# v projected in two column tiles without doubled tokens, scores of three chunks interleaved, round loops unrolled

**Trace summary.** The page is one execution under the profiler, slowest core; times in us unless marked ns, Lnnn a source line. Parts: engine busy times, 40 slices in busy tenths (PEclk is TensorE's granted clock), DMA queues, the critical chain, the costliest instruction groups (busy, mean ns, idle before and its releaser), DMA issues. The chain is left out here.

```text
span 505.0 us, 16211 instructions
## 1 busy us (share of the span) xinstructions
PE 460.2 (91%) x7384; PEld 357.5 (71%) x7410; DVE 209.0 (41%) x490; ACT 172.2 (34%) x360; POOL 45.9 (9%) x57
## 2 busy tenths in 40 slices
PE   6298998999998999996999999999998998898987
PEld 2298665777876777875687877788885566676766
DVE  2667366244443334443226353132236651515342
ACT  1035740325530326530227441344424214242320
POOL 1211021002010002010002010000011020202020
PEclk9699999999999989999899999999999999989999
DMA  8930000000000000000000000000000000000001
GB/s 183 252 35 1 1 1 1 3 1 5 3 3 3 3 1 4 3 3 4 3 3 3 3 3 4 3 3 3 4 1 1 0 1 2 1 0 0 0 0 64
DMA packets 9368, 7.70 MB, mean 15 GB/s; under 512 B 5712, under 2 KB 8664, under 8 KB 8920
## 3 DMA queue, kind: packets, MB, share of 16 engines
q1 hardware_dynamic: 7752, 6.10, 5.3%
q10 hardware_dynamic: 1552, 0.60, 0.6%
HBM read 5.92 MB, written 0.79 MB: 13 GB/s over the span
## 5 line engine op out<-in xcount | busy, mean ns | idle before, releaser
L142 PE MATMUL bank<-clock_feed 128*128 128x512 bf16 (+2 forms) x397 | 114.5, 363 | 22.3 <-issue 6.3
L560 ACT COPY square<-bank 128x512 f32<-128x512 f32 x72 | 41.6, 586 | 131.2 <-PE bank L300 131.1
L300 PEld LDWEIGHTS bank<-step,square 64*64 64x64 f32 x2304 | 72.5, 135 | 14.5 <-issue 14.1
L300 PE MATMUL bank<-step,square 64*64 64x64 f32 x2304 | 82.0, 221 | 0.0
L142 PEld LDWEIGHTS bank<-clock_feed 128*128 128x128 bf16 x423 | 42.0, 103 | 54.7 <-issue 25.2
L496 DVE SCALAR_TENSOR_TENSOR step<-resid,square 128x512 f32<-128x512 f32 x60 | 41.0, 691 | 88.1 <-ACT square L560 88.1
L300 PEld LDWEIGHTS bank<-resid 64*64 64x64 f32 x1920 | 61.4, 136 | 12.1 <-issue 12.1
L300 PE MATMUL bank<-resid 64*64 64x64 f32 x1920 | 69.7, 223 | 0.0
L563 ACT ACTIVATE resid<-bank 128x512 f32<-128x512 f32 x72 | 42.6, 596 | 49.7 <-PE bank L300 49.5
L341 POOL TENSOR_TENSOR probs<-expd,row_inv 128x512 f32<-128x512 f32 x24 | 24.5, 1042 | 196.5 <-DVE row_inv L337 196.5
L241 PE MATMUL bank<-yT,wT 96*96 (+1 forms) x128 | 34.1, 398 | 0.0
(11 more groups left out here) (141 smaller groups left out, 484.2 us busy)
## 6 DMA issues: line engine op xcount, KB each, us to landing
pixels<-in_x_dram SPq DMA_DIRECT2D x3, 1024.0 KB, 13.1
out_dram<-y SPq DMA_DIRECT2D x4, 192.0 KB, 1.9
w_tok<-in_L_tok_W_dram SPq DMA_DIRECT2D x1, 576.0 KB, 18.7
qkv_raw<-in_L_attn_w_qkv_dram SPq DMA_DIRECT2D x1, 432.0 KB, 19.4
qkv_raw<-in_L_ffn_W_qkv_dram SPq DMA_DIRECT2D x1, 432.0 KB
b_raw<-in_L_ffn_B_lora_dram SPq DMA_DIRECT2D x6, 48.0 KB
proj_raw<-in_L_attn_w_proj_dram SPq DMA_DIRECT2D x1, 144.0 KB, 20.0
proj_raw<-in_L_ffn_W_proj_dram SPq DMA_DIRECT2D x1, 144.0 KB
```

The costliest lines, as they stand in the source:

```text
L142: pe.matmul(spare[:, 0:columns], clock_feed[:, 0:P], clock_feed[:, 0:columns], start=True, stop=True)
L300: t = pe.matmul(dst[halves[e], n * TOKENS:(n + 1) * TOKENS], lhsT[halves[e], c, n, :], rhs_of(e, n, b, pair), start=True, stop=True)
L560: act.copy(square[:, c, :, :], blocks(bank[c][:, :])).then_inc(square_copied[c], 1)
```

**Timings so far.**

| what | value |
|---|---|
| time, median of 3 runs | 505.96 us (505.16 to 510.35) |
| span of the profiled execution | 505.0 us |
| TensorE (PE) busy | 460.2 us, 91% |
| of that `keep_clock` (L142) | 114.5 us |
| VectorE (DVE) busy | 209.0 us, 41% |
| ScalarE (ACT) busy | 172.2 us, 34% |
| GpSimd (POOL) busy | 45.9 us, 9% |
| v projection, base weights (L252), 128 records | 29.4 us |
| v projection, LoRA part (L256), 32 records | 7.8 us |
| scores (L268), 384 records | 26.1 us |

**Task.**

```python
h = tok(x)                                    # (16, 64, 192)
# layer 1 (Nystrom): q, k, v = y @ w_qkv.T, per head
S = softmax(q @ k.T / sqrt(hd))               # 64 x 64 per head and image
V = S.T / max(sum(S, -2))
for _ in range(6):
    KV = S @ V
    V = 0.25 * V @ (13*I - KV @ (15*I - KV @ (7*I - KV)))
h = h + proj(S @ V @ (S @ v))
# layer 2: qkv = y @ W_qkv.T + b_qkv + sum over the top 2 experts of 2 * gate * (y @ A.T) @ B.T
h = h + proj(softmax(q @ k.T * scale) @ v)
```

**Modification.**

- v: for each image, one matmul per partition half and weight half instead of one over both: the stationary operand is the image's 64 tokens straight from `yT` (and `loraT`), written to PSUM partitions 0 to 63 or 64 to 127, and the moving operand is the 96 columns of the weight that belong to the even or the odd heads. All four images fit in one bank of PSUM. `yT_round`, `loraT_round`, their copies and their semaphore are gone.
- v's evacuation: two ScalarE copies instead of eight in a Nystrom block; one VectorE add of 128x384 instead of two in an attention block. The v bias is laid out once, by two ScalarE copies in the first stage.
- scores: the loop over the three chunks (32 rows of the array each) is now the innermost. One feed matmul stands ahead of all, and v follows behind them; before, feed, scores of a chunk and v of an image took turns.
- the two `Fori` loops over rounds are Python loops, with constant addresses.

```diff
+        def value_columns(weights, e):
+            return weights[:, 2 * DIM:3 * DIM].rearrange("p (g e d) -> p e g d", e=2, d=HEAD)[:, e, :, :]
+
+        def project_v(pe, weights, lora_on, ahead, b):
+            tokens = bass.ds(ahead * ROUND_TOKENS + b * TOKENS, TOKENS)
+            dst = V_BANK[:, b * HALF:(b + 1) * HALF].rearrange("p (g d) -> p g d", d=HEAD)
             for kc in range(2):
-                t = pe.matmul(dst, yT_round[:, kc, b, :, :].rearrange("p r t -> p (r t)"),
-                              weights[:, kc, 2 * DIM:3 * DIM], start=(kc == 0),
-                              stop=(kc == 1 and not lora_on))
+                for e in range(2):
+                    t = pe.matmul(dst[halves[e], :, :], yT[:, kc, tokens], value_columns(weights[:, kc, :], e),
+                                  start=(kc == 0), stop=(kc == 1 and not lora_on))
             if lora_on:
-                t = pe.matmul(dst, loraT_round[:, b, :, :].rearrange("p r t -> p (r t)"),
-                              bT[:, 2 * DIM:3 * DIM], start=False, stop=True)
+                for e in range(2):
+                    t = pe.matmul(dst[halves[e], :, :], loraT[:, tokens], value_columns(bT, e), start=False, stop=True)
...
-        def scores(pe, c):
-            rows = slice(32 * c, 32 * c + 32)
+        def scores(pe):
             for slot in range(SLOTS):
                 half, image_pair = slot // 2, slot % 2
                 for image in range(2):
                     cols = slice((2 * image_pair + image) * TOKENS, (2 * image_pair + image + 1) * TOKENS)
-                    t = pe.matmul(SCORE_BANK[c][halves[image], slot * P:(slot + 1) * P],
-                                  q_round[rows, half, cols], k_round[rows, :, half, cols],
-                                  start=True, stop=True)
-            t.then_inc(scores_ready[c], 1)
+                    for c in range(GROUPS):
+                        rows = slice(32 * c, 32 * c + 32)
+                        t = pe.matmul(SCORE_BANK[c][halves[image], slot * P:(slot + 1) * P],
+                                      q_round[rows, half, cols], k_round[rows, :, half, cols],
+                                      start=True, stop=True)
+                        if slot == SLOTS - 1 and image == 1:
+                            t.then_inc(scores_ready[c], 1)
...
-            for c in range(GROUPS):
-                keep_clock(pe, SCORE_BANK[c], 1, FEED_COLUMNS)
-                scores(pe, c)
-                if c == 0 and not v_first:
-                    pe.wait_ge(tokens_ready, 3 if lora_on else 2)
-                    project_v(pe, weights, lora_on, 0)
-                if c < GROUPS - 1 or last_v:
-                    project_v(pe, weights, lora_on, c + 1)
+            keep_clock(pe, SCORE_BANK[0], 1, FEED_COLUMNS)
+            scores(pe)
+            for b in range(QUAD):
+                project_v(pe, weights, lora_on, ahead, b)
...
-                    for j in range(2):
-                        act.wait_ge(v_ready, j + 1)
-                        for image in range(2):
-                            for e in range(2):
-                                last = act.copy(
...
+                    act.wait_ge(v_ready, 1)
+                    for m in range(2):
+                        last = act.copy(gram_v[:, :, m * QUAD:(m + 1) * QUAD, TOKENS:GRAM_V]
+                                        .rearrange("p c b d -> p b c d"),
+                                        V_BANK[:, 0:QUAD * HALF]
+                                        .rearrange("p (b m c d) -> p m b c d", b=QUAD, m=2, c=GROUPS)[:, m, :, :, :])
+                    last.then_inc(v_copied, 1)
...
-            if back and front:
-                project_v(pe, wT[1], True, QUAD - 1)
...
-        def spread_tokens(act, ahead):
-            for kc in range(2):
-                act.copy(yT_round[:, kc, :, :, :], twice(yT[:, kc, :], ahead)).then_inc(tokens_ready, 1)
...
+                    act.wait_ge(v_bias_loaded, 16)
+                    for e in range(2):
+                        act.copy(v_bias[halves[e], :].rearrange("p (g d) -> p g d", d=HEAD),
+                                 v_both[halves[e], :].rearrange("p (g e d) -> p e g d", e=2, d=HEAD)[:, e, :, :])
...
-        with nc.Fori(1, ROUNDS - 1) as q:
+        for q in range(1, ROUNDS - 1):
             nystrom_block(inverse=q, softmax=q + 1, mix=q - 1)
...
-        with nc.Fori(0, ROUNDS - 1) as q:
+        for q in range(ROUNDS - 1):
             attention_block(back=q, front=q + 1)
```

More of the change, by code:

```diff
@@ L108, in vit_tower_kernel @@
         ffn_bias = sb("ffn_bias", [P, DIM])
-        v_bias = sb("v_bias", [P, DIM])
+        v_bias = sb("v_bias", [P, HALF])
         gate_bias = sb("gate_bias", [P, EXPERTS])
@@ L160, in copy_yT @@
             return last
-        yT_round = sb("yT_round", [HALF, 2, QUAD, 2, TOKENS])
-        loraT_round = sb("loraT_round", [LORA, QUAD, 2, TOKENS])
         q_round = sb("q_round", [HALF, 2, ROUND_TOKENS])
         k_round = sb("k_round", [HALF, 2, 2, ROUND_TOKENS])
-        v_flat = sb("v_flat", [P, QUAD * DIM + PAD])
-        v_round = v_flat[:, 0:QUAD * DIM].rearrange("p (b m) -> p b m", b=QUAD)
+        v_flat = sb("v_flat", [P, QUAD * HALF + PAD])
+        v_round = v_flat[:, 0:QUAD * HALF].rearrange("p (b m) -> p b m", b=QUAD)
         kv_flat = sb("kv_flat", [P, GROUPS * BLOCKS * HEAD + PAD])
@@ L185, in vit_tower_kernel @@
         kv_next = sb("kv_next", [P, GROUPS, BLOCKS, HEAD])
-        tokens_ready = sem("tokens_ready")
         q_ready, k_ready, v_ready = sem("q_ready"), sem("k_ready"), sem("v_ready")
@@ L218, in vit_tower_kernel @@
         mixedT_copied = sem("mixedT_copied")
-        round_sems = range(tokens_ready.num, mixedT_copied.num + 1)
-        Q_BANK, K_BANK, V_BANK = (bank[5], bank[6]), (bank[3], bank[4]), (bank[5], bank[6])
+        round_sems = range(q_ready.num, mixedT_copied.num + 1)
+        Q_BANK, K_BANK, V_BANK = (bank[5], bank[6]), (bank[3], bank[4]), bank[5]
         def blocks(ap):
@@ L246, in project_q_k @@
                     t.then_inc(q_ready if i < 2 else k_ready, 1)
-        def project_v(pe, weights, lora_on, b):
-            dst = V_BANK[b // 2][:, (b % 2) * DIM:(b % 2 + 1) * DIM]
+        def value_columns(weights, e):
[3 more added lines that the diff above has]
+            dst = V_BANK[:, b * HALF:(b + 1) * HALF].rearrange("p (g d) -> p g d", d=HEAD)
             for kc in range(2):
-                t = pe.matmul(dst, yT_round[:, kc, b, :, :].rearrange("p r t -> p (r t)"),
-                              weights[:, kc, 2 * DIM:3 * DIM], start=(kc == 0),
-                              stop=(kc == 1 and not lora_on))
+                for e in range(2):
+                    t = pe.matmul(dst[halves[e], :, :], yT[:, kc, tokens], value_columns(weights[:, kc, :], e),
+                                  start=(kc == 0), stop=(kc == 1 and not lora_on))
             if lora_on:
-                t = pe.matmul(dst, loraT_round[:, b, :, :].rearrange("p r t -> p (r t)"),
-                              bT[:, 2 * DIM:3 * DIM], start=False, stop=True)
-            if b % 2:
+                for e in range(2):
+                    t = pe.matmul(dst[halves[e], :, :], loraT[:, tokens], value_columns(bT, e), start=False, stop=True)
+            if b == QUAD - 1:
                 t.then_inc(v_ready, 1)
-        def scores(pe, c):
-            rows = slice(32 * c, 32 * c + 32)
+        def scores(pe):
             for slot in range(SLOTS):
@@ L267, in scores, with scores_and_v @@
                     cols = slice((2 * image_pair + image) * TOKENS, (2 * image_pair + image + 1) * TOKENS)
-                    t = pe.matmul(SCORE_BANK[c][halves[image], slot * P:(slot + 1) * P],
-                                  q_round[rows, half, cols], k_round[rows, :, half, cols],
-                                  start=True, stop=True)
-            t.then_inc(scores_ready[c], 1)
-        def scores_and_v(pe, weights, lora_on, v_first, last_v=True):
+                    for c in range(GROUPS):
[5 more added lines that the diff above has]
+                            t.then_inc(scores_ready[c], 1)
+        def scores_and_v(pe, weights, lora_on, ahead):
             pe.wait_ge(q_copied, 2)
@@ L277, in scores_and_v @@
             pe.wait_ge(k_odd_copied, 2)
-            if v_first:
-                pe.wait_ge(tokens_ready, 3 if lora_on else 2)
-                project_v(pe, weights, lora_on, 0)
-            for c in range(GROUPS):
-                keep_clock(pe, SCORE_BANK[c], 1, FEED_COLUMNS)
-                scores(pe, c)
-                if c == 0 and not v_first:
-                    pe.wait_ge(tokens_ready, 3 if lora_on else 2)
-                    project_v(pe, weights, lora_on, 0)
-                if c < GROUPS - 1 or last_v:
-                    project_v(pe, weights, lora_on, c + 1)
+            keep_clock(pe, SCORE_BANK[0], 1, FEED_COLUMNS)
+            scores(pe)
+            for b in range(QUAD):
```

(47 more changed lines are left out.)

**Estimate beforehand.** TensorE's stream was taken to set the pace, with VectorE capping attention blocks. Savings of 10.5, 8, 4 and 1.5 us were summed to 24 us, less 2 us for clock and waits: 484 us, range 475 to 495.

**Effect.** Run time went down by 8.1%.

The changed kernel takes 465.3 us (median; 464.55 to 466.15, 4 runs) beside 505.58 us for the kernel before on the same chip. The ratio is 0.9186, 95% interval 0.915 to 0.922.

The account below looks back on a forecast made before the run.

Parts of the forecast that it names:

- TensorE's own stream sets the pace: Scores and v in Nystrom and attention blocks: TensorE runs without a gap, 7.3 us in a Nystrom block.
- 1.7 us for 48 passes: Scores: with three row groups side by side, 48 interleaved passes take about 1.7 us instead of 3.1.
- a floor of 36 ns a pass: Small matmuls on TensorE: 32 passes of 64x64 take 1.15 us, 36 ns each, taken as their floor.
- v was sized: v on two column tiles: 1.6 us instead of 3 for four images, 2.4 instead of about 4.3 with LoRA.
- capped at 2.7 us by VectorE: Attention blocks: softmax starts on the last chunk some 4 us earlier, but VectorE's queue caps this at about 2.7 us.
- 0.3 us for each of five block changes: Loops over rounds: unrolling takes perhaps 0.3 us from each of five block changes, 1.5 us.
- The clock and unforeseen waits: Whole kernel: 2 us taken off the summed gain of 24 us.
- the strongest way to the slower side: Scores and v: clock halves some 4 us each round, about 510 us; slower by over 1% had chance 0.03.
- three Nystrom blocks: Nystrom blocks with an inverse: each saves about 3.5 us, three times, 10.5 us.
- three attention blocks: Attention blocks: about 2.7 us each under VectorE's cap, 8 us for three.
- the two fronts: The two fronts without a partner: about 2 us saved in each, 4 us.
- 484 us with 11 us lost: Scores: if row groups do not overlap, 1.4 us in each of eight rounds is lost, 11 us: 493 us.

**Why the prediction had the direction and half the size.**

The main cause of the measured 40 us: TensorE's own stream sets the pace, and running the small matmuls of the scores and of v side by side took work out of it. That was worth 32 us over eight rounds. Another 9 us came from writing out the loops, above all from one turn of the Nystrom loop. Built up step by step, the kernel took 506.3 us before, 497.1 with the loops written out, 473.7 with the scores interleaved behind one feed matmul as well, and 465.3 with v in two column tiles.

1. "TensorE's own stream sets the pace" was right for the Nystrom blocks and, up to the last step, for the attention blocks. Interleaving the scores took 2.8 us from each Nystrom block and 2.6 from each attention block, all that it took from TensorE. It does not hold for the first attention front, which runs without a partner: with the chunks' scores one after another again (469.8 us) that stretch took 98.54 us, and 98.56 in the changed kernel.

2. The scores were priced at 1.7 us for 48 passes, from a floor of 36 ns a pass. This step failed. The floor was read from 64x64 matmuls that ran on two tiles at a time, so it was the rate of two tiles and not a limit on issue. With three row groups and two column halves six passes start together, the next six 0.107 us later, and the 48 take 1.04 us, 22 ns each; the 16 passes of one chunk alone took 1.02 us. The scores' own rate before, 65 ns a pass on two tiles, divided by the three row groups gives these 22 ns. The Trainium skill, TensorE: Matmul & The Clock Gate, Part 3 (Packing small matmuls), says that matmuls in distinct row groups run at the same time, and the trace agrees: 12 passes are under way at once where there were 4.

3. What stands between small matmuls has a price of its own, which the prediction left out. Three chunks one after another with nothing between them take 2.02 us; with v and a feed between them they took 3 x 1.02 us. With nothing between, a chunk overlaps with the next: about the change from one to the other the pairs of passes start 0.04 to 0.07 us apart instead of 0.107. In one run v's 16 passes take 2.71 us and not 3.02. Of the 2.0 us that the scores gained per round, 1.0 is this and 1.0 is the order.

4. v was sized well on TensorE: four images take 1.5 us in a Nystrom block, where 1.6 was forecast, and 2.15 with LoRA, where 2.4 was. The whole v step took 8.4 us from the time. In the Nystrom blocks it gave 2.3, 1.8 and 1.8 us, against 1.2 by the matmuls alone (2.71 less 1.47). Most of the rest is a wait that is gone. In the kernel with the scores interleaved but v as before (473.7 us), TensorE waited for VectorE's `step` once in each of the three Nystrom blocks, by the waits between 84 and 298 us:

```profile
PE bank L142 <- DVE step L492: 1.8, 3, 1.0
```

The waits are 0.97, 0.40 and 0.40 us long, the first in the block that gained most. The rows before the first one show where it comes from:

```profile
109.95 1.95 ACT L582 COPY gram_v<-bank 64x96 f32<-64x96 f32 x8
...
111.93 1.56 ACT L556 COPY square<-bank 128x512 f32<-128x512 f32 x3
112.55 1.89 DVE L492 SCALAR_TENSOR_TENSOR step<-resid,square 128x512 f32<-128x512 f32 x3 [1.27 <-ACT square L556]
113.39 0.27 PE L142 MATMUL bank<-clock_feed 128*128 128x256 bf16 x1 [0.97 <-DVE step L492]
```

ScalarE spends 1.95 us on v's eight evacuation copies, its `square` copies come behind them, VectorE waits 1.27 us for these, and TensorE for VectorE. In the changed kernel two copies take 0.53 us at this place, `square` follows at once, and TensorE has no such wait:

```profile
110.13 0.53 ACT L577 COPY gram_v<-bank 128x192 f32<-128x192 f32 x2
...
110.54 1.34 ACT L553 COPY square<-bank 128x512 f32<-128x512 f32 x2
...
112.52 0.28 PE L142 MATMUL bank<-clock_feed 128*128 128x256 bf16 x1
```

The kernel with chunks in turn and the new v lacks the wait too. The prediction had no term for v's evacuation. The link is read from these rows; no run changed the copies alone.

5. The attention blocks were held to be capped at 2.7 us by VectorE. The cap is there, but later: from the kernel with only the loops written out to the changed one they gained 3.7 us each (22.34 to 18.63 us), and only then does TensorE wait 0.79 us for VectorE's `mixed` copies. That is why the v step gave 1.06 us there, though TensorE had about 2 us less to do. With the scores' chunks back in turn, 1.0 us longer on TensorE, an attention block lost only 0.58 us.

6. Unrolling was priced at 0.3 us for each of five block changes, 1.5 us. This was the largest miss: writing out the loops and nothing else was worth 9.2 us (ratio 0.9804, 0.976 to 0.985). The Nystrom loop alone was worth 6.2 us. At its one turn TensorE stood idle for 4.89 us where the straight-line kernel has 1.26, and the same work behind it took 1.85 us more (13.70 against 11.85) because the granted clock was at half, 1.2 GHz, for the start of it. The 0.3 us is near what the block changes of the attention loop cost, 0.3 to 0.6 us each over 1.26, and misses this turn by a factor of eighteen. In the profiled executions some 7.4 of the 9.3 us lie at the block changes and behind the turn; the other 1.9 are low-clock stretches that were not tied to a turn (3.1 us of them before, 1.25 with the loops written out). Why TensorE waits at the turn is open: the trace names no releaser. The instruction queue moves three packets between 234 and 242 us, where the kernel with the loops written out moves one over its turn (230 to 238 us); whether the wait is for them, no run tests.

7. The clock and unforeseen waits were given 2 us against the change, and the strongest way to the slower side was that more small tiles and fewer feeds would let it fall. The opposite happened. Over the Nystrom blocks of the changed kernel the granted clock is full, its scores stretch included, and the mean over the run rose from 0.975 to 0.984. Low-clock stretches do remain: one at 70.4 us, behind 2.05 us of idle time, where the clock was 0.53 for 3.1 us:

```profile
70.40:73.50 3.10, 3.06 (x13) 2.16 (x14) 1.38 (x4) 1.24 (x3) 1.83 (x2) 0.53 0.00 0
```

The kernel with interleaved scores and the old v and the one with the chunks in turn lack it. They reached the next block 1.4 and 1.2 us earlier, although both have more work there. Before, such stretches at 180 and 442 us cost 1.5 and 1.6 us. Versions that kept the loop in question lacked them, and the kernel before took from 505.0 us at a mean clock of 0.980 to 509.2 us at 0.970 in seven executions. So they differ from one execution to the next, and of the difference of the two profiled spans 3.1 us are such stretches before, less the 1.2 to 1.4 of the changed kernel. What starts them was not found.

The terms against their measure, from the lengths of the blocks: three Nystrom blocks 10.5 us forecast and 14.3 measured; three attention blocks 8 and 11.1; the two fronts 4 and about 6.1; loops and clock together minus 0.5 (1.5 of unrolling less 2 taken off) and 9.3. The first three are measured from the kernel with only the loops written out to the changed one, the last from the kernel before to the one with only the loops written out. The terms sum to 40.8 us, the difference of the two spans. The fronts' 6.1 is the least certain: the stretch up to Nystrom block 1, which holds one of them, took 85.9 to 89.8 us in four kernels with the same code there. Two figures of the prediction don't follow from its own terms: its savings in a Nystrom block add up to some 3.3 us and not 3.5, and 484 us with 11 us lost is 495 and not 493.

**To carry to other kernels.**

A rate read from matmuls that already share the array is the rate of that number of tiles, not the floor of the next arrangement. Take the rate of the same shape and scale it by the number of tiles that will be in flight: 65 ns a pass on two tiles became 22 ns on six. Put small matmuls of one tile shape next to each other, the row groups and column halves in turn, and keep full-array work out from between them. A hardware loop whose body is long is to be looked at on its turn, engine by engine, not on its entry: equal rounds with unequal lengths give it away. Check the granted clock first, since a low-clock stretch lengthens a round in the same way.

**What the runs showed of the hardware.**

- Six passes of 32 rows by 64 columns, on three row groups and two column halves, start together and take no longer than two: 48 in 1.04 us against 16 in 1.02 us. When chunks on different rows follow one another with nothing between, they overlap in part: three of 16 passes take 2.02 us.
- The turn of a long loop held TensorE 4.9 and 5.2 us in two traces, while GpSimd had started 3.4 us earlier in the first of them. Both times the granted clock was low behind it (0.50 over 240.6 to 243.3 us in the first, 0.57 over 236 to 244 us, the wait's end included, in the second). The two turns and the end of the shorter attention loop held it 1.9, 1.8 and 1.6 us, and a change of blocks in straight-line code 1.26 us.
- A half-clock stretch can come in the midst of busy work and not come back in the next kernel at the same place: at about 180 us in one trace (0.59 over 179 to 183 us), at 66 us in another (0.50 from 67 to 73 us), each time amid scores and v that TensorE worked through without a gap. The first cost 1.5 us.
